# One block of the squarings moved from before the second pass to behind it, and from VectorE to ScalarE

## What was changed

Block 4, the first of the second round, leaves the group between the passes and becomes the first of the group behind the second pass. TensorE runs blocks 4, 5, 6, 7 there ahead of the transposes, and block 8 between them as before. Block 4 is evicted by ScalarE in place of VectorE. ScalarE's calls count from the start of the group, so each of its slots now holds the block one before, and one call is added at the end.

```diff
-E_BN1, E_BN2, E_LN1, E_LSTM, E_LN2 = (0, 5), (5, 9), (9, 14), (14, 20), (20, 24)
+E_BN1, E_BN2, E_LN1, E_LSTM, E_LN2 = (0, 4), (4, 9), (9, 14), (14, 20), (20, 24)
...
-BLOCKS_BY_DVE = [E_BN1[0] + 4, E_LN1[0] + NT] + list(range(*E_LSTM))
+BLOCKS_BY_DVE = [E_LN1[0] + NT] + list(range(*E_LSTM))
...
                     act_block(act, E_BN2[0] + 2)
                     a.activation(yaff[:, 1, :], bank(5), ACT.Identity, bias=AFF[:, 5:6], scale=AFF[:, 4:5]).then_inc(yaff_ok, 1)
                     act_block(act, E_BN2[0] + 3)
+                    act_block(act, E_BN2[0] + 4)
...
                     v.tensor_tensor(AFF[:, 2:4], cols("L0_be1"), AFF[:, 2:4], ALU.subtract).then_inc(bn_affine, 1)
-                    dve_blocks(dve, E_BN1)
```

## The computation

```python
# layer 0: aggregation, a product, a batch norm over all graphs and nodes, relu, a product, a batch norm
agg = jnp.einsum('nm,bmd->bnd', A_hat, features)
h = jax.nn.relu(_batchnorm(agg.reshape(-1, d) @ W1.T + b1, g1, be1))
out = _batchnorm(h @ W2.T + b2, g2, be2)
...
# layer 1 (next to run): layernorm of x + out, then aggregation over the nodes
h = jax.nn.relu(jnp.einsum('ts,bsh->bth', adj, x @ Wg0 + bg0))
...
# layer 3 needs the largest eigenvalue of L, which depends on the adjacency alone
lam_max = jnp.linalg.eigvalsh(L)[-1] + 1e-08
```

## Baseline

| | |
|---|---|
| time, median of 3 runs | 310.33 us (310.31 to 310.64) |
| the profiled execution's own time | 310.03 us |
| its span, slowest core | 308.2 us |
| TensorE (PE) busy | 291.0 us, 94% |
| VectorE (DVE) busy | 220.1 us, 71% |
| ScalarE (ACT) busy | 205.6 us, 67% |
| shares of the chain that ended last | PE 64%, DVE 16%, ACT 12% |
| matmuls of the squarings (L505) | 96, 28.2 us |

### Profiler output for the unedited kernel

One profiled execution on the slowest core, in us unless ns is written; L12 is line 12 of the kernel. 1 busy time (PEld: TensorE's weight loads), 2 busy tenths in 40 slices (PEclk: granted clock), 3 DMA queues, 4 the chain that ended last, 5 costly groups with the idle time before them and its releaser, 6 DMA issues.

```text
span 308.2 us, 5028 instructions; the slowest of 8 cores (306.9 to 308.2 us)
## 1 busy us (share of the span) xinstructions
PE 291.0 (94%) x1665; PEld 217.8 (71%) x1665; DVE 220.1 (71%) x759; ACT 205.6 (67%) x436; POOL 92.1 (30%) x149
## 2 busy tenths in 40 slices
PE   8899999998998999999999999989979998999991
PEld 7776667776774444778568999966768866777781
DVE  0889979898896876751054657786457888899866
ACT  1767787578768896755376666776334289999850
POOL 0648988546100000320000011040022320385661
PEclk9999999999999999999999999999999999999997
DMA  6799910000000000000000000000000058400002
GB/s 194 178 317 291 337 46 2 0 0 0 2 0 0 2 0 2 0 0 2 0 0 0 2 0 3 0 1 0 2 1 0 2 115 199 97 2 3 2 1 68
DMA packets 4393, 14.43 MB, mean 47 GB/s; under 512 B 656, under 2 KB 1168, under 8 KB 3984
## 3 DMA queue, kind: packets, MB, share of 16 engines
q1 hardware_dynamic: 4368, 14.12, 16.1%
HBM read 10.45 MB, written 0.52 MB: 36 GB/s over the span
## 4 chain that ended last, share of the span: by engine, by line
PE 64%; DVE 16%; ACT 12%; DMA 2%; issue 2%; POOL 1%; POOLq 0%; DVEq 0%; ACTq 0%
PE PS L1595 9%; PE PS L1655 9%; PE PS L440 7%; PE PS L442 6%; PE PS L441 6%; ACT SM L834 5%; PE PS L1666 4%; PE PS L1573 4%; ACT PT L846 4%; PE PS L456 3%; PE PS L505 3%; PE PS L448 3%; DMA front<-in_front 2%; DVE bst L1114 2%; DVE agg_split L1135 2%
## 5 line engine op out<-in xcount | busy, mean ns | idle before, releaser
L386 POOL TENSOR_TENSOR AFFINE<-VE,MHALF 128x2 f32<-128x2 f32 (+3 forms) x36 | 32.1, 892 | 92.4 <-DVE NMEAN L378 46.3
L440 PE MATMUL PS<-mats,hnL 128*128 128x512 f32 x88 | 38.8, 441 | 2.8 <-DVE hnL L1233 2.6
L442 PE MATMUL PS<-mats,hnH 128*128 128x512 f32 x88 | 34.6, 393 | 0.0
L441 PE MATMUL PS<-mats,hnH 128*128 128x512 f32 x88 | 34.4, 391 | 0.0
L736 ACT ACTIVATE GA<-PS,GB 128x128 f32<-128x128 f32 (+3 forms) x72 | 25.6, 427 | 7.4 <-PE PS L1666 4.0
L505 PE MATMUL PS<-powers 128*128 128x512 f32 x96 | 28.2, 425 | 0.7 <-ACT powers L535 0.7
L412 ACT ACTIVATE hn<-XR,AFFINE 128x128 f32<-128x128 f32 x56 | 23.2, 486 | 7.6 <-POOL AFFINE L399 7.5
L1595 PE MATMUL PS<-hr,W 128*128 128x512 f32 x64 | 27.7, 593 | 0.1
L694 ACT ACTIVATE hr<-H,AFF 128x512 f32<-128x512 f32 x32 | 24.3, 809 | 3.0 <-PE PS L1595 2.5
L1398 DVE CUSTOM_DVE_ANT_0 SM<-PS,adjN,NS 128x512 f32<-128x512 f32 x32 | 22.6, 746 | 1.7 <-PE PS L456 1.0
L440 PEld LDWEIGHTS PS<-mats,hnL 128*128 128x128 f32 x88 | 16.5, 188 | 9.4 <-DVE hnL L1233 3.9
(11 more groups left out here) (288 smaller groups left out, 670.9 us busy)
## 6 DMA issues: line engine op xcount, KB each, us to landing
XR<-in_x SPq DMA_DIRECT2D x7, 512.0 KB, 14.2
W<-in_blocks SPq DMA_DIRECT2D x1, 3008.0 KB, 26.6
powers<-qk SPq DMA_DIRECT2D x12, 128.0 KB, 2.5
mats<-qk SPq DMA_DIRECT2D x12, 128.0 KB, 2.4
front<-in_front SPq DMA_DIRECT2D x1, 1112.5 KB, 7.2
adjN<-in_adjN SPq DMA_DIRECT2D x1, 1024.0 KB, 13.2
ROW<-in_rows SPq DMA_DIRECT2D x1, 704.0 KB, 18.6
X<-in_x SPq DMA_DIRECT2D x1, 512.0 KB, 8.2
```

What stands on the lines that cost most here:

```text
L386: g.tensor_tensor(ln_of(RSTD, j), ln_of(VE, j), MHALF[:, 0:LN_TILES[j]], ALU.pow).then_inc(ln_rstd, 1)
L440: t.matmul(ps, low[:, m, :], matH[:, m, :], start=start and m == 0, stop=False)
L441: t.matmul(ps, high[:, m, :], matL[:, m, :], start=False, stop=False)
L442: last = t.matmul(ps, high[:, m, :], matH[:, m, :], start=False, stop=stop and m == NT - 1)
```

## Expected

The prediction took the chain of waits through TensorE and the small batch-norm and layer-norm steps as the bound. It summed +0.9 - 0.15 - 0.1 = about +0.65 us, giving 311.0 us, range 310.4 to 311.5 us.

## On the chip

Change in run time: +0.77%.

The changed kernel takes 312.82 us (312.45 to 313.03, 6 runs) against 310.44 us (310.00 to 310.64, 6 runs) for the kernel before: ratio 1.0077, 95% interval 1.0066 to 1.0088, so about 2.4 us slower. That is slower than any time of the stated range.

What follows compares the result with a forecast made beforehand.

Steps and rivals of the forecast that it cites:

- the clock would hold: Gap between the passes: TensorE idles some 2 us without block 4, with no loss of granted clock expected.
- no rival: Behind the second pass: squarings merely fill waits, only the transposes' 0.5 us moves on; about 310.5 us; within 0.2%: 0.37.
- The block in the gap is nearly free there: First gap, between the passes: without block 4 the second pass can start at most about 0.1 us earlier.
- The transposes of the first graph come 0.5 us later: Behind the second pass: four blocks now stand ahead of these transposes, which come about 0.5 us later.
- the block that opens the new round: Behind the second pass: block 8 needs block 7's eviction, now behind the second graph's affine, and starts 1.2 us later.
- The first aggregation behind the pass 0.9 us late: Next layer: blocks 9 and 10 follow without slack; the first aggregation, which waited 0.28 us, starts about 0.9 us late.
- A later wait, for the last low half: After the first aggregation: this 0.41 us wait moves by about 0.55 us only and gives back some 0.15 us.

## Looking back

### Why the prediction was wrong

The main cause of the loss is TensorE's clock. Moving the block out of the gap between the passes leaves TensorE without a matmul for 2.13 us, and on some of the cores the granted clock then stands at 0.50 for some microseconds, most or all of them in the second pass. That costs 1.7 us: with the gap emptied and the queue behind the pass as before (the block left out altogether) the kernel took 311.65 us against 310.04 us, and its second pass was 1.69 us longer on the slowest core. With the gap filled again by work that nobody reads, the changed kernel was 0.9 us over the kernel before (310.97 against 310.04 us) in place of 2.4, and the clock stayed at 1.00 on all cores. The wait of the kernel before from which the prediction argued that the clock would hold:

```profile
230.71 0.51 PE L440 MATMUL PS<-mats,hnL 128*128 128x512 f32 x1 [1.32 <-DVE hnL L1233]
```

- The step that failed: the prediction saw the idle of about 2 us coming and expected no loss of clock from it, because 1.3 us of idle elsewhere had left the granted clock at 1.00. That idle was one wait of 1.32 us, the longest of TensorE in that trace; 2.13 us lay outside what the trace had shown. The loss of clock stood at nothing in the sum, measured 1.7 us, and no rival carried it. On core 2 the median matmul of the pass went from 592 to 1061 ns, and on core 0 the clock stood at 0.50 over whole microseconds. The Trainium skill, page "TensorE: Matmul & The Clock Gate", section "What's actually happening", names two states of that clock, 1.2 and 2.4 GHz; this trace agrees, with 0.50 and 1.00.
- The block in the gap is nearly free there, about 0.1 us: right about its own time, which was even less. Without it the second pass started 8.13 us after the last products of the first pass began, against 8.14 us before. But "free" was read as "of no use", and its use was to keep TensorE busy.
- The transposes of the first graph come 0.5 us later, and the block that opens the new round waits for an eviction that stands behind the second graph's affine: right. With the gap filled the transposes came 0.43 us later, and that block 1.16 us (1.2 forecast), both counted from the start of the pass; the block waited 1.06 us for the eviction.
- The first aggregation behind the pass 0.9 us late: 0.73 us. The prediction took its wait of 0.28 us as all the slack there; it now starts 0.06 us after the small matmul ahead of it (134.19 to 134.25 us), where it started 0.50 us after it before (130.81 to 131.31), so the slack was 0.44 us. Evicting the block's predecessor ahead of the affine, with the gap filled, took 0.34 of the 0.73 us back.
- A later wait, for the last low half (the remainder that the rounding of the second graph's normalised values leaves over), gives 0.15 us back, as that half moves by 0.55 us only: wrong, it gave nothing back. By the prediction's own figures it would have given back 0.35 us (0.9 less 0.55), and the sum would have been 0.45 us. The wait grew from 0.41 to 0.50 us: ScalarE's later evictions also hold the normalisations of the first graph, VectorE now waits 0.24 us for one of them (134.81 us), and its steps for the second graph follow later. The bias product behind that wait came 0.77 us late.

These errors nearly cancel by luck: with no 0.1 us gained in the gap the stretch behind the pass costs about 0.75 us where the prediction had 0.65.

The terms add up: 1.70 us of clock and 0.75 us behind the pass are 2.45 us; measured are 2.4 us. What was forecast is about what the cores lost whose clock stayed at 1.00 (core 1: 0.76 us at the bias product), but the metric is the slowest core.

### What to carry to other kernels

A filler block that brings no time where it stands may be what keeps TensorE's clock up: before taking matmuls out of a wait, price the new longest single stretch without a matmul, and if it is longer than any that the trace shows to be harmless, put the half clock into the sum as a term or at least as a rival. A filler needs no useful result: repeating the block into a bank that is overwritten brought the loss here from 2.4 to 0.9 us. And when a queue on an in-order engine shifts by one slot, look which wait now stands behind which other work; here that was about half of the smaller term, 0.34 of 0.73 us.

### What the hardware showed

The idle stretch was between 2.11 and 2.13 us on all eight cores of the profiled execution after, yet only cores 0, 2, 3, 4 and 5 lost the clock. In the six timed runs two to five of the eight cores have a mean granted clock of 0.991 or less, not the same ones each time; as at least two do in each of these runs, the time of the slowest core is steady. The fall did not come at the same point on each core. On core 0 it came about 1 us after the matmuls had begun again (core 0 restarts at 95.55 us; the figures are TensorE's busy time and count, PEclk, DMA share and GB/s):

```profile
95.00:96.00 1.00, 0.45 (x1) 1.00 0.00 0
96.00:97.00 1.00, 1.00 (x3) 0.76 0.00 0
97.00:98.00 1.00, 1.00 (x2) 0.50 0.00 0
98.00:99.00 1.00, 1.00 (x3) 0.50 0.00 0
99.00:100.00 1.00, 1.00 (x3) 0.54 0.00 0
100.00:101.00 1.00, 1.00 (x4) 1.00 0.00 0
```

On core 4, which restarts at 94.59 us, the clock fell while TensorE was still idle, and its pass was the shortest of the five, 28.71 us against 28.82 to 28.84:

```profile
94.00:94.50 0.50, 0.00 (x0) 0.85 0.00 0
94.50:95.00 0.50, 0.41 (x1) 0.50 0.00 0
```

What decides which cores lose it, no run here shows. The Trainium skill, page "TensorE: Matmul & The Clock Gate", section "What's actually happening", says that activity is watched over a window that runs freely and does not start with the kernel, so that the warm-up of the same kernel differs from run to run. Cores that differ here after the same 2.11 to 2.13 us of idle fit that.
